# Attention in an eight-core pre-norm block: the exponentials' two halves transposed by the DMA engines instead of TensorE

## The edit

The 128 x 128 transposes on TensorE and VectorE's copies of them are gone. SyncE issues one DMA transpose for each item, which reads both halves (`phl`, up to 128 x 1024 bf16) and writes `pT`, SBUF to SBUF. `phl` and `pT` have three buffers each instead of two; the two PSUM banks that held transposes now hold scores, so scores have four banks. Loads of queries, keys and values in attention are issued by ScalarE, loads of `x` blocks and stores of the attention result by GpSimd.

```diff
-    phl = [at(f"phl{i}", 120 + 2 * i, [128, 1024], BF16) for i in range(2)]
-    pT = [at(f"pT{i}", 124 + 2 * i, [128, 1024], BF16) for i in range(2)]
+    phl = [at(f"phl{i}", 120 + 2 * i, [128, 1024], BF16) for i in range(3)]
+    pT = [at(f"pT{i}", 126 + 2 * i, [128, 1024], BF16) for i in range(3)]
...
     def sync_prog(e):
...
-        for n in range(NCK):
-            g, j = chunks[n]
-            if n + 2 < NCK:
-                load_k(n + 2)
...
+        for i in range(NI):
+            n = items[i][3]
+            e.wait_ge(ac_hi, i + 1)
+            e.wait_ge(gp_lo, i + 1)
+            if i >= 3:
+                e.wait_ge(pe_pv, i - 2)
+            e.dma_start_transpose(
+                out=pT[i % 3].ap()[:, 0:2 * n].rearrange("p (b q) -> p b q",
+                                                         q=128),
+                in_=phl[i % 3].ap()[:, 0:2 * n]).then_inc(t_dn[i % 3], 16)
...
         def scores(i):
-            if i >= 2:
-                e.wait_ge(ac_abs, i - 1)
-            out = bank(i % 2)[:, 0:n]
+            if i >= 4:
+                e.wait_ge(ac_abs, i - 3)
+            out = bank(i % 4)[:, 0:n]
...
-        def weights_t(i):
-            n = items[i][3]
-            e.wait_ge(ac_hi, i + 1)
-            if i >= 2:
-                e.wait_ge(dv_pt, i - 1)
-            o = bank(2 + i % 2).bitcast(BF16)
-            for kb in range(n // 128):
-                e.transpose(o[:, kb * 128:(kb + 1) * 128],
-                            phl[i % 2].ap()[:, kb * 128:(kb + 1) * 128],
-                            c_idb.ap())
-            e.wait_ge(gp_lo, i + 1)
-            for kb in range(n // 128):
-                mm = e.transpose(
-                    o[:, 512 + kb * 128:512 + (kb + 1) * 128],
-                    phl[i % 2].ap()[:, 512 + kb * 128:512 + (kb + 1) * 128],
-                    c_idb.ap())
-            mm.then_inc(pe_t, 1)
...
         def values(i):
-            e.wait_ge(dv_pt, i + 1)
+            e.wait_ge(t_dn[i % 3], 16 * (i // 3 + 1))
...
-        def weights_out(i):
-            n = items[i][3]
-            e.wait_ge(pe_t, i + 1)
...
     def scalar_prog(e):
...
             e.wait_ge(dv_st, i + 1)
             if i >= 2:
                 e.wait_ge(gp_lo, i - 1)
-                e.wait_ge(pe_t, i - 1)
+            if i >= 3:
+                e.wait_ge(t_dn[i % 3], 16 * (i // 3))
...
+            ck = i // 4
+            if i % 4 == 0 and 1 <= ck < NCK - 1:
+                load_k(e, ck + 1)
+                if chunks[ck - 1][0] == chunks[ck - 1][1] and \
+                        chunks[ck - 1][0] + 2 < NU:
+                    load_t(e, chunks[ck - 1][0] + 2)
+            if i % 4 == 2 and 1 <= ck < NCK - 1:
+                load_v(e, ck + 1)
...
     def gpsimd_prog(e):
...
         def finish(t):
             e.tensor_tensor(o, o, c_bp.ap(), op=OP.add).then_inc(gp_x1, 1)
+            e.wait_ge(gp_x1, t + 1)
+            e.dma_start(out=x1d.ap()[epi_blk[t]], in_=o
+                        ).then_inc(x1_st[s], 16)
+            if t + 2 < NBLK:
+                e.dma_start(out=xb[t % 2].ap(), in_=xr3[epi_blk[t + 2]]
+                            ).then_inc(xb_ld[t % 2], 16)
```

More of the change, by code:

```diff
@@ L138, in build_core @@
     p_sb = [at(f"p_sb{i}", 116 + 2 * i, [128, 512]) for i in range(2)]
-    phl = [at(f"phl{i}", 120 + 2 * i, [128, 1024], BF16) for i in range(2)]
-    pT = [at(f"pT{i}", 124 + 2 * i, [128, 1024], BF16) for i in range(2)]
-    js = at("js", 128, [128, 512])
-    xb = [at(f"xb{i}", 130 + 4 * i, [128, 1024]) for i in range(2)]
+    phl = [at(f"phl{i}", 120 + 2 * i, [128, 1024], BF16) for i in range(3)]
+    pT = [at(f"pT{i}", 126 + 2 * i, [128, 1024], BF16) for i in range(3)]
+    js = at("js", 132, [128, 512])
+    xb = [at(f"xb{i}", 134 + 4 * i, [128, 1024]) for i in range(2)]
     f_w = [at("wk2", 0, [128, 16384], BF16), at("wr", 32, [128, 16384], BF16),
@@ L195, in build_core @@
     gp_lo = sem("gp_lo")
-    pe_t = sem("pe_t")
-    dv_pt = sem("dv_pt")
+    t_dn = [sem(f"t_dn{i}") for i in range(3)]
     pe_pv = sem("pe_pv")
@@ L204, in build_core @@
     fw_ld = [sem(f"fw_ld{i}") for i in range(3)]
+    xin_ld0 = sem("xin_ld0")
     xin_ld = sem("xin_ld")
@@ L273, in group_end, with chunk_end, load_t, load_k @@
         return 2 * (g + 1) * (g + 2)
+    def chunk_end(n):
+        return 4 * (n + 1)
+    def load_t(e, g):
+        e.wait_ge(st_t, 16 * (g + 1))
+        if g >= 2:
+            e.wait_ge(pe_qk, group_end(g - 2))
+        e.dma_start(out=T[g % 2].ap(), in_=td.ap()[g]).then_inc(t_ld[g % 2], 16)
+    def load_k(e, n):
+        j = chunks[n][1]
+        e.wait_ge(st_k[j % 2], 16 * (j // 2 + 1))
+        if n >= 2:
+            e.wait_ge(pe_qk, chunk_end(n - 2))
+        e.dma_start(out=K[n % 2].ap(), in_=kd.ap()[j]).then_inc(k_ld[n % 2], 16)
+    def load_v(e, n):
+        j = chunks[n][1]
+        e.wait_ge(st_v[0], 32 * (j + 1))
+        e.wait_ge(st_v[1], 32 * (j + 1))
+        if n >= 2:
+            e.wait_ge(pe_pv, chunk_end(n - 2))
+        e.dma_start(out=bass.AP(V[n % 2], 0,
+                                [[8192, 128], [2048, 4], [1, 2048]]),
+                    in_=bass.AP(vd, j * 4 * 128 * 2048,
+                                [[2048, 128], [128 * 2048, 4], [1, 2048]])
+                    ).then_inc(v_ld[n % 2], 16)
     def c_u(u):
@@ L334, in store_k @@
                         ).then_inc(st_k[u % 2], 16)
[L336 to L374, removed]
         store_k(0)
@@ L379, in sync_prog @@
             if u == NU - 1:
-                load_t(0)
+                load_t(e, 0)
                 e.wait_ge(pe_g, g_v(NU - 2, 7) + 1)
-                load_k(0)
-                load_v(0)
+                load_k(e, 0)
+                load_v(e, 0)
             e.wait_ge(ps_free, g_t(u, 7) + 1)
@@ L393, in sync_prog @@
                             ).then_inc(st_v[b % 2], 16)
[L396 to L409, removed]
-        for n in range(NCK):
-            g, j = chunks[n]
-            if n + 2 < NCK:
-                load_k(n + 2)
[L414 to L425, removed]
+        for i in range(NI):
[8 more added lines that the diff above has]
+                in_=phl[i % 3].ap()[:, 0:2 * n]).then_inc(t_dn[i % 3], 16)
+        e.wait_ge(pe_pv, NI)
         e.dma_start(out=f_w[1].ap(), in_=wcd.ap()[1]).then_inc(fw_ld[1], 16)
-        e.dma_start(out=f_w[2].ap(), in_=wcd.ap()[2]).then_inc(fw_ld[2], 16)
         for i in range(4):
             e.wait_ge(x1_st[i], 16 * NU)
+        e.dma_start(out=f_w[2].ap(), in_=wcd.ap()[2]).then_inc(fw_ld[2], 16)
         load_x1r(e, 0)
@@ L455, in load_xin @@
             e.dma_start(out=xin[b].ap(), in_=x1d.ap()[4 * u + b]
-                        ).then_inc(xin_ld, 16)
+                        ).then_inc(xin_ld0 if u == 0 else xin_ld, 16)
     def load_x1r(e, t):
@@ L630, in values @@
                 e.wait_ge(dv_o, i - 1)
-            v, w = V[ck % 2], pT[i % 2]
+            v, w = V[ck % 2], pT[i % 3]
             for kb in range(n // 128):
                 ph = w.ap()[:, kb * 128:(kb + 1) * 128]
-                pl = w.ap()[:, 512 + kb * 128:512 + (kb + 1) * 128]
+                pl = w.ap()[:, n + kb * 128:n + (kb + 1) * 128]
                 last = kb == n // 128 - 1
@@ L654, in bank_ready @@
             if p < 8:
-                if p < 1:
+                if p < 3:
                     e.wait_ge(ac_abs, NI)
-                elif p < 3:
-                    e.wait_ge(dv_pt, NI)
                 else:
@@ L706, in tensor_prog @@
                 transposes2(0, 0)
-            if 1 <= i <= NI:
-                weights_t(i - 1)
             if i == NI:
@@ L1058, in vector_prog @@
         for i in range(NI + 2):
-            if 1 <= i <= NI:
-                weights_out(i - 1)
             if i < NI:
@@ L1084, in vector_prog @@
                 if u + 1 < NU and mo == 3:
-                    e.wait_ge(xin_ld, 64 * (u + 2))
+                    e.wait_ge(xin_ld, 64 * (u + 1))
                     ln2_stats(e, wait=False)
@@ L1099, in ln2_stats @@
         if wait:
-            e.wait_ge(xin_ld, 64)
+            e.wait_ge(xin_ld0, 64)
         for b in range(4):
@@ L1208, in scalar_prog @@
                 hi_out(g_v(u, i), vS[b % 2].ap()[:, h * 512:(h + 1) * 512])
+        e.wait_ge(pe_g, G_ALL)
         e.wait_ge(st_t, 16 * NU)
@@ L1213, in scalar_prog @@
         e.wait_ge(st_v[1], 32 * NU)
+        load_k(e, 1)
+        load_v(e, 1)
+        load_t(e, 1)
         phase = [0] * 4
@@ L1220, in scalar_prog @@
             blk = 4 * g + s
-            e.activation(a, bank(i % 2)[:, 0:n], AF.Abs, scale=1.0 / 32,
+            e.activation(a, bank(i % 4)[:, 0:n], AF.Abs, scale=1.0 / 32,
                          bias=s_r.ap()[:, blk:blk + 1]).then_inc(ac_abs, 1)
@@ L1240, in scalar_prog @@
                          ).then_inc(ac_p, 1)
-            e.activation(phl[q].ap()[:, 0:n], a, AF.Exp, bias=new
+            e.activation(phl[i % 3].ap()[:, 0:n], a, AF.Exp, bias=new
                          ).then_inc(ac_hi, 1)
```

(16 more changed lines are left out.)

## The computation

```python
def layernorm(x): return (x - mean(x)) / sqrt(var(x) + 1e-5)

def attn(x, Wq, bq, Wk, bk, Wv, bv, Wo, bo):
    q, k, v = x @ Wq.T + bq, x @ Wk.T + bk, x @ Wv.T + bv
    s = abs(q @ k.T / 32)                      # scores * sign(scores)
    w = softmax(where(causal, s, -inf))
    return (w @ v) @ Wo.T + bo

def ffn(x, Wr, Wk, Wv, mu_r, mu_k):
    xp = shift_by_one_row(x)                   # first row zero
    r = sigmoid((mu_r * x + (1 - mu_r) * xp) @ Wr.T)
    k = (mu_k * x + (1 - mu_k) * xp) @ Wk.T
    return r * (square(relu(k)) @ Wv.T)

x = x + attn(layernorm(x), ...)
x = x + ffn(layernorm(x), ...)
```

## Where the time went without the edit

| | before |
|---|---|
| median of 3 runs | 3374.16 us (3371.45 to 3957.13) |
| the profiled execution, its own time | 3371.57 us |
| span of its slowest core (cores 3362.7 to 3370.0) | 3370.0 us |
| mean granted TensorE clock, by core | 0.997 to 0.998 |
| TensorE matmuls busy | 3303.1 us (98% of the span) |
| VectorE / ScalarE / GpSimd busy | 1169.0 / 694.8 / 682.3 us |
| TensorE in the chain that ended last | 95% |
| GpSimd `phl<-p_sb,phl` (lo half), 144 times | 155.6 us busy, 1080 ns each |
| VectorE `pT<-ps` (copy of full-width transposes), 120 times | 82.9 us busy, 691 ns each |
| DMA, whole span | 376.89 MB, mean 112 GB/s |
| attention, window 1200 to 1700 us | TensorE busy 497.37 of 500 us, DMA busy share 0.36 |

### One profiled run, no edit

One profiled execution on the slowest core, in us unless ns is written; L12 is line 12 of the kernel. 1 busy time (PEld: TensorE's weight loads), 2 busy tenths in 40 slices (PEclk: granted clock), 3 DMA queues, 4 the chain that ended last, 5 costly groups with the idle time before them and its releaser, 6 DMA issues.

```text
span 3370.0 us, 44058 instructions; the slowest of 8 cores (3362.7 to 3370.0 us)
## 1 busy us (share of the span) xinstructions
PE 3303.1 (98%) x16345; PEld 1588.1 (47%) x16666; DVE 1169.0 (35%) x1977; ACT 694.8 (21%) x1298; POOL 682.3 (20%) x548
## 2 busy tenths in 40 slices
PE   7999999999889999999999999999999999999999
PEld 3444444444444454454444454444444444444444
DVE  7543333321233333232232232236344244244140
ACT  3211111111112222122222222222221221221220
POOL 3146100000121211121121121113333133143141
PEclk9999999999999999999999999999999999999999
DMA  5257422214663525252252243232311021021011
GB/s 171 88 180 261 144 95 91 89 66 153 204 223 133 200 101 186 92 197 100 100 175 101 101 144 123 90 120 74 133 69 64 12 76 50 26 76 44 32 51 38
DMA packets 73647, 376.89 MB, mean 112 GB/s; under 512 B 7648, under 2 KB 7904, under 8 KB 65376
## 3 DMA queue, kind: packets, MB, share of 16 engines
q1 hardware_dynamic: 66096, 348.88, 29.9%
q0 software_dynamic: 6912, 25.17, 2.3%
q10 hardware_dynamic: 432, 0.01, 0.0%
HBM read 277.57 MB, written 96.47 MB: 111 GB/s over the span
## 4 chain that ended last, share of the span: by engine, by line
PE 95%; DMA 2%; DVE 1%; DVEq 1%; issue 1%; POOL 0%; ACT 0%; POOLq 0%; ACTq 0%; SPq 0%
PE ps L641 7%; PE ps L748 7%; PE ps L642 7%; PE ps L600 7%; PE ps L746 7%; PE ps L602 6%; PE ps L747 6%; PE ps L598 6%; PE ps L640 6%; PE ps L560 3%; PE ps L571 3%; PE ps L558 3%; PE ps L577 3%; PE ps L574 3%; PE ps L556 3%; PE ps L696 3%
## 5 line engine op out<-in xcount | busy, mean ns | idle before, releaser
L1343 POOL TENSOR_TENSOR phl<-p_sb,phl 128x512 bf16<-128x512 f32 (+2 forms) x144 | 155.6, 1080 | 1642.2 <-ACT phl L1241 1642.2
L600 PE MATMUL ps<-K,T 128*128 128x512 bf16 (+3 forms) x1151 | 412.9, 361 | 0.6
L602 PE MATMUL ps<-K,T 128*128 128x512 bf16 (+3 forms) x1152 | 413.3, 361 | 0.1
L598 PE MATMUL ps<-K,T 128*128 128x512 bf16 (+3 forms) x1140 | 408.7, 361 | 3.0 <-DVE vS L824 1.8
L641 PE MATMUL ps<-V,pT 128*128 128x512 bf16 x1049 | 399.1, 380 | 6.8 <-issue 0.4
L642 PE MATMUL ps<-V,pT 128*128 128x512 bf16 x1056 | 401.8, 381 | 0.4
L640 PE MATMUL ps<-V,pT 128*128 128x512 bf16 x933 | 355.1, 381 | 1.6 <-DVE pT L976 1.6
L1221 ACT ACTIVATE a_sb<-ps,s_r 128x512 f32<-128x512 f32 (+2 forms) x144 | 93.8, 651 | 866.3 <-PE ps L602 859.7
L1024 DVE SCALAR_TENSOR_TENSOR o_sb<-o_sb,s_al,ps 128x1024 f32<-128x1024 f32 x112 | 143.4, 1280 | 319.3 <-PE ps L642 319.3
L974 DVE COPY pT<-ps 128x1024 bf16<-128x1024 bf16 x120 | 82.9, 691 | 432.2 <-PE ps L618 432.2
L560 PE MATMUL ps<-yT,a_lo 128*128 128x512 bf16 x510 | 193.3, 379 | 0.7
(11 more groups left out here) (166 smaller groups left out, 4845.8 us busy)
## 6 DMA issues: line engine op xcount, KB each, us to landing
K<-kd SPq DMA_DIRECT2D x36, 2048.0 KB, 8.0
V<-vd SPq DMA_DIRECT2D x36, 2048.0 KB, 8.0
xa<-x SPq DMA_DIRECT2D x32, 512.0 KB, 18.0
kd<-yT SPq DMA_DIRECT2D x8, 2048.0 KB, 15.9
td<-tS SPq DMA_DIRECT2D x8, 2048.0 KB, 7.4
vd<-vS SPq DMA_DIRECT2D x32, 512.0 KB, 3.4
T<-td SPq DMA_DIRECT2D x8, 2048.0 KB, 16.7
xb<-x SPq DMA_DIRECT2D x32, 512.0 KB, 10.9
```

The lines of the kernel that those rows point to most:

```text
L598: e.matmul(out, th, hl(kk, k, 0, 0, n), start=(k == 0), stop=False)
L600: e.matmul(out, th, hl(kk, k, 4096, 0, n), start=False, stop=False)
L602: mm = e.matmul(out, tl, hl(kk, k, 0, 0, n), start=False, stop=(k == NCH - 1))
```

## A guess before measuring

The prediction took TensorE to bound the attention stage, busy 98% of the span. Its sum was 3374 - 59 (transposes gone) + 10 (new waits) = 3325 us, range 3300 to 3560.

## On the chip

Change in run time: +3.0%.

| | before | after |
|---|---|---|
| median | 3374.36 us | 3487.01 us (3449.65 to 3811.04, 4 runs) |
| ratio to before, 95% interval | | 1.0301 (1.025 to 1.0352): slower |
| spans of the cores, profiled run | 3362.7 to 3370.0 us | 3383.3 to 3495.4 us |
| granted TensorE clock, by core | 0.997 to 0.998 | 0.973 to 0.987 |

The account below looks back on a forecast made before the run.

Parts of the forecast that it names:

- 59 us leave TensorE: Attention stage: 1056 transposes of 0.056 us each, in TensorE's path, go away, 59 us in all.
- A transpose lands in some 4 us plus queueing, and 16 us are there: Full attention items: a DMA transpose at a quarter of the plain load rate has 16 us to land, so stays hidden.
- 10 us of new waits: Allowance of 10 us for waits on short diagonal items, at the first items and at the last one.
- The way to the slower side: Attention: transposes need 14 us each, not under 10.3; 112 full items x 3.7 us, about 3740 us; slower by over 2%: 0.36.

## Review

### Why the prediction was wrong

**The main cause.** The kernel became 3.0% slower because the transposes that start a group of 512 queries land far too late. There the DMA engines are busy with 6 to 13 MB of loads and stores, and TensorE, with nothing else to do, waits for the transposes: 167.0 us on the slowest core, which sets the time, and 150 of them at the starts of seven groups. With each group's 2 MB load of queries issued three items later and one 4 MB weight load cut into four and moved away, and nothing else changed, the kernel went from 3.0% slower to 0.3% faster than before.

The account of core 1, before to after, from the two traces (attention is taken from the first score matmul to the first matmul of the feed-forward stage):

```
attention                        1453.0 -> 1570.1    +117.1
  transposes leave TensorE       1056 x 0.056         -59
  TensorE idle                     18.6 ->  169.5    +150.9   (167.0 of it for transposes)
  busy at half the granted clock    8.7 ->   58.0     +24.7   (half of the 49.3 more)
                                                 sum +117
last stage                       1033.8 -> 1044.8     +11.0
```

**59 us leave TensorE: right.** With plain copies instead of transposes and the burst taken away, attention took 1388.5 to 1394.9 us on the cores, against 1449.0 to 1454.5 before: 60 us less.

**A transpose lands in some 4 us plus queueing, and 16 us are there: right for the usual item, wrong where it counted.** The median landing was 6.3 us, and inside a group the values came 15.3 us after the issue; nothing waited there. This was the step that failed: the prediction set a usual landing time against a usual slack. At a group's start the slack is 11.7 us, because the matmuls that lie between are those of short diagonal items, and the first two transposes of each group landed 17 to 86 us after their issue on the slowest core, because loads of keys (K), queries (T), values (V) and `x`, stores and, once, the 4 MB weight load `wk` are in flight together. The trace of the kernel before held the sign (landing times on its page; then the stretches and, from the view of waits, 885 to 960 us, the waits around the start of its group 1):

```profile
T<-td SPq DMA_DIRECT2D x8, 2048.0 KB, 16.7
...
930.00:940.00 10.00, 6.52 (x31) 2.74 (x28) 0.00 (x0) 0.00 (x0) 0.00 (x0) 1.00 0.98 331
940.00:950.00 10.00, 3.73 (x14) 1.82 (x16) 6.52 (x12) 3.03 (x7) 6.68 (x3) 0.59 0.97 337
...
DVE o_sb L1030 <- DMA xb<-x: 26.6, 2, 17.0
PE ps L613 <- ACT phl L1241: 12.3, 3, 8.0
```

A load of T landed 16.7 us after its issue against 8.0 for a load of K of the same size, and the DMA engines were 0.97 to 0.98 busy from 930 to 950 us. Even then it cost something where a small transfer had little slack: VectorE waited 17.0 us for a 512 KB load of `x`, and through the softmax TensorE stood for 8.0 us. The transposes joined that queue with 12 us to spare, at every group.

**10 us of new waits: the term that was mis-sized.** It was 151 us more idle time, and with it two things that were left out. 25 us came because the granted clock fell to 0.50 (1.2 of 2.4 GHz) while TensorE stood idle and stayed there in part after it resumed. 11 us came in the last stage, from a wait of the same kind (page after, view of waits):

```profile
DVE o_sb L964 <- DMA xb<-x: 17.5, 5, 12.8
PE ps L635 <- DVE y2T L973: 8.5, 1, 8.5
```

GpSimd issued the last 512 KB load of `x` 0.5 us behind a 4 MB weight load of SyncE, which the kernel before issued 20 us later, and it landed after 18.3 us instead of 4.3; VectorE waited 12.8 us for it, TensorE 8.5 us for VectorE, and then the clock was at 0.50 for 10.2 us. On the eight cores that load took 14 to 18 us and the last stage 1041 to 1045 us; with ScalarE issuing the stores and the loads of `x` it took 4 to 6 us, and the stage 1031.5 to 1032.0 us. The edit that thins the other loads did not touch this: with it the last stage still took 1043 to 1046 us.

**The way to the slower side: right in direction, wrong in shape.** The prediction let every full item take 14 us. No steady pace was missed; a few items at 7 places took 150 of the 167.0 us. The range, to 3560 us, held the time; the direction did not come out, as the forecast was 3325 us.

**What transposing adds.** The Trainium skill, "DMA: Bandwidth & Descriptors", section "Latency and other measured facts", gives 261 GB/s for DMA transposes. The traces reach it only at best: on the slowest core the quickest full item moved its 262,144 bytes in 0.94 us from first to last packet, 279 GB/s, but of the 49 full items that had no other DMA in flight beside them the median took 1.46 us, 180 GB/s. Plain copies of the same packets took 1.30 us there, 202 GB/s, so alone a transpose is nearly as fast. Beside other traffic it is not: at the start of group 1 the DMA engines moved 92 to 167 GB/s with transposes in flight on the slowest core, and 298 to 349 GB/s with plain copies of the same packets. In the whole kernel transposing costs 1.1% more than plain copies when the burst is gone (0.9969 against 0.9854 of the time before) and about as much with it (1.0301 against 1.0169). Why a transpose slows the engines is not shown; the packets' durations show that it does.

**Who issues.** The same page's section "Issuing engines are not separate DMA queues" says that DMAs run on the same 16 DMA engines and interleave, whichever engine issues them. The runs agree: with the stores moved from GpSimd to ScalarE TensorE still idled 74 to 89 us on every core, and with all loads given to GpSimd 91 to 137 us. Giving the transposes a queue to themselves did not give them DMA engines to themselves.

### What to carry to other kernels

A small DMA on the critical path must be costed against the fullest moment of the DMA engines that it meets, and against the slack of just that item; a mean DMA share of 0.36 in attention did not show it. Before a transfer with little slack is put in, spread the bulk loads that have much: here that edit was worth 3.3%, and one 512 KB load beside a 4 MB one still cost some 11 us. On a program over several cores the worst core sets the time, so a rare long wait counts in full.

### What was not expected of the hardware

- The DMA engines can be busy and slow: their busy share was above 1.1 at 92 to 167 GB/s while transposes, a load and GpSimd's traffic overlapped. From 926 to 1015 us a quarter of the 256-byte transpose packets took over 300 ns (mean 363, median still 18), and a 2 MB load of V landed after 79.3 us instead of 8.7.
- A late DMA can hold its issuing engine: the issue of a transpose kept SyncE for up to 49.5 us (1.3 us as a rule), and the issue of a plain copy up to 21.9 us, so that the next item's transpose was issued late as well.
- The same program on eight cores with the same work drew very different waits: 69 to 167 us of idle time in attention, in one execution. In its longest wait a core's DMA engines moved 370 or 378 GB/s on two cores and 102 to 179 on the other six; what decides it is not shown.
